# Order tables for the engines' work in even and odd attention steps, with the value products in two bursts

## The edit

Each engine's work in a step follows tables now, one entry for even and one for odd steps. TensorE has 16 score products in an order of its own for each parity (`S` for the maxima, `T` by key), and the other work stands at one of 17 places between them. All four value rounds of a pair lie in the even step: rounds 1 and 3 in front of its sixth product, rounds 2 and 0 behind its last one; the odd step has none. ScalarE's, VectorE's and GpSimd's other work is put at other places among the eight, in most cases in front of the place's exponential or reduction where it stood behind it. The `w13` loads go from four (steps 57 to 60, two experts each) to six with semaphores of their own (steps 56 to 61), and two of the loads of sorted rows go from steps 49 and 50 to 40 and 44. The arithmetic of every instruction stays as it was.

```diff
@@ -49,6 +49,15 @@
 MASKED = -3.0e38
 SCALE = float(L) ** -0.5
 FIRST, LAST = -7, STEPS + 4
+W13_AT = {56: (0, 1), 57: (1, 2), 58: (2, 3), 59: (3, 4), 60: (4, 6), 61: (6, 7)}
+W13_PART = {e: k for k, es in enumerate(W13_AT.values()) for e in range(*es)}
+TENSOR_ORDER = ('STSTSTSTSSSTTTST', 'STTSSSTTSTTSSTST')
+MAX_T_AT, PROJECT_AT, YT_AT, LATENT_AT, SUMS_AT, OUT_AT = ((4, 1), ((8, 16), (2, 9)), (12, 15), (13, 10),
+                                                           (1, 8), (1, 16))
+VALUES_AT = {(0, 5): ((1, True, False), (3, False, False)),
+             (0, 16): ((2, False, False), (0, False, True))}
+MAX_LOW_AT, OUT_ADD_AT, ROPE_AT, SUMS_USED_AT = (4, 1), (1, 8), ((5, 8), (2, 8)), 5
+MAX_HIGH_AT, Y_COPY_AT, YT_COPY_AT, HIGH_K_AT, HIGH_Q_AT = (0, 0), (1, 8), 4, ((4, 6), (5, 6)), (6, 7)
 XL, XV = 5, 3
 XW = ETABLE // XL
 KH, KL, QH, QL = range(4)
...
-            WORK = {(0, -1): (add_q, 1, 1), (0, 1): (low_k, 1, 1), (1, 1): (add_k, 0, 0), (1, 2): (low_q, 1, 0),
-                    (2, -1): (low_q, 1, 1), (2, 0): (add_k, 0, 1), (3, -1): (add_q, 0, 0), (3, 2): (low_k, 0, 0)}
+            WORK = {(0, -1): (add_q, 1, 1),
+                    (0, 1): (low_k, 1, 1),
+                    (1, -1): (low_q, 1, 0),
+                    (2, -1): (low_q, 1, 1),
+                    (2, 0): (add_k, 0, 0),
+                    (2, 3): (add_k, 0, 1),
+                    (3, -1): (add_q, 0, 0),
+                    (3, 1): (low_k, 0, 0)}
 
...
-            ROWS_AT, W13_AT, W2_AT = {49: 3, 50: 4, 51: 0, 53: 1, 55: 2}, {57: (0, 2), 58: (2, 4), 59: (4, 6), 60: (6, 7)}, 62
+                act.dma_start(w13[:, es, :], d["w13"][:, es, :]).then_inc(w13_in[W13_PART[es.start]], 16)
+
...
+                    pair = values_of(n)
+                    if (n % 2, i) == Y_COPY_AT and pair is not None:
+                        act.wait_ge(pv_done, pair + 1)
+                        if pair:
+                            act.wait_ge(z_ready, pair)
...
                 last.then_inc(ye_ready, 1)
 
+            def scores(m, i):
+
+                b = i % 2
+                q = QT - 1 - key_tile(b, i // 2)
+                w = max(P * (q + 1), 2 * P)
+                k = 8 * m + i
+                if i == 0:
+                    pe.wait_ge(filled[m % SLOTS], 48 * (m // SLOTS + 1))
+                if k >= SBANKS:
+                    pe.wait_ge(s_max, k - SBANKS + 1)
+                nc.tensor.matmul(S[k % SBANKS][:, 0:w], KQ[0:KROWS, 1, m % SLOTS, T * b + P * q:T * b + P * (q + 1)],
+                                 KQ[0:KROWS, 0, m % SLOTS, T * b:T * b + w], start=True, stop=True).then_inc(s_ready, 1)
+
+            def scores_by_key(n, i):
+
+                b = i % 2
+                j = key_tile(b, i // 2)
+                q0 = min(P * j, T - 2 * P)
+                k = 8 * n + i
+                if k == 0:
+                    pe.wait_ge(ones_set, 1)
+                if i == 0:
+                    pe.wait_ge(mx_in[n % 2], 32 * (n // 2 + 1))
+                if k >= 2:
+                    pe.wait_ge(exp_done, k - 1)
+                nc.tensor.matmul(ST[b][:, 0:T - q0], KQ[0:SROWS, 0, n % SLOTS, T * b + P * j:T * b + P * (j + 1)],
+                                 KQ[0:SROWS, 1, n % SLOTS, T * b + q0:T * (b + 1)], start=True, stop=True
+                                 ).then_inc(st_ready, 1)
+
             for n in range(FIRST, LAST):
                 G, part = chunk(n)
                 if n == STEPS:
...
                     x_transpose(1)
                     hidden(0)
-                for slot in range(QT):
-                    if 0 <= n + 2 < STEPS:
-                        m = n + 2
-                        for b in range(2):
-                            q = QT - 1 - key_tile(b, slot)
-                            w = max(P * (q + 1), 2 * P)
-                            k = 8 * m + 2 * slot + b
-                            if slot == 0 and b == 0:
-                                pe.wait_ge(filled[m % SLOTS], 48 * (m // SLOTS + 1))
-                            if k >= SBANKS:
-                                pe.wait_ge(s_max, k - SBANKS + 1)
-                            nc.tensor.matmul(S[k % SBANKS][:, 0:w],
-                                             KQ[0:KROWS, 1, m % SLOTS, T * b + P * q:T * b + P * (q + 1)],
-                                             KQ[0:KROWS, 0, m % SLOTS, T * b:T * b + w],
-                                             start=True, stop=True).then_inc(s_ready, 1)
-                    if 0 <= n < STEPS:
-                        for b in range(2):
-                            j = key_tile(b, slot)
-                            q0 = min(P * j, T - 2 * P)
-                            k = 8 * n + 2 * slot + b
-                            if n == 0 and slot == 0 and b == 0:
-                                pe.wait_ge(ones_set, 1)
-                            if slot == 0 and b == 0:
-                                pe.wait_ge(mx_in[n % 2], 32 * (n // 2 + 1))
-                            if k >= 2:
-                                pe.wait_ge(exp_done, k - 1)
-                            nc.tensor.matmul(ST[b][:, 0:T - q0],
-                                             KQ[0:SROWS, 0, n % SLOTS, T * b + P * j:T * b + P * (j + 1)],
-                                             KQ[0:SROWS, 1, n % SLOTS, T * b + q0:T * (b + 1)],
-                                             start=True, stop=True).then_inc(st_ready, 1)
+                kinds = TENSOR_ORDER[n % 2]
+                for at in range(len(kinds) + 1):
                     m = n + 1
-                    if slot == 0 and 0 <= m < STEPS:
...
@@ -1407,14 +1425,15 @@
                         last.then_inc(out_ready, 1)
                         issued["o"] += 1
                     pair = values_of(n)
-                    if (n % 2, slot) == (0, 1) and pair is not None:
-                        value_round(pair, 2, True, False)
-                    if (n % 2, slot) == (0, 3) and pair is not None:
-                        value_round(pair, 3, False, False)
-                    if (n % 2, slot) == (1, 0) and pair is not None:
-                        value_round(pair, 1, False, False)
-                    if (n % 2, slot) == (1, 2) and pair is not None:
-                        value_round(pair, 0, False, True)
+                    if (n % 2, at) in VALUES_AT and pair is not None:
+                        for j, first, final in VALUES_AT[n % 2, at]:
+                            value_round(pair, j, first, final)
+                    if at < len(kinds):
+                        i = kinds[:at].count(kinds[at])
+                        if kinds[at] == "S" and 0 <= n + 2 < STEPS:
+                            scores(n + 2, i)
+                        if kinds[at] == "T" and 0 <= n < STEPS:
+                            scores_by_key(n, i)
 
             x_transpose(2)
...
 
                 if e == 0:
-                    dve.wait_ge(w13_in, 16 * 4)
                     for m in range(STEPS - HG, STEPS):
                         dve.wait_ge(filled[m % SLOTS], 48 * (m // SLOTS + 1))
+                dve.wait_ge(w13_in[W13_PART[e]], 16)
                 nc.vector.tensor_copy(w13H[:, e, :], w13[:, e, :]).then_inc(w_high, 1)
                 dve.wait_ge(w_high, e + 1)
...
+                for i in range(9):
                     if (n, i) in SPLIT:
                         split_expert(SPLIT[n, i])
                     if n in (STEPS + 1, STEPS + 2) and i == 0:
                         low_xT(n - STEPS - 1)
-                    if 0 <= n + 2 < STEPS:
+                    m = n + 1
+                    if i == MAX_LOW_AT[n % 2] and 0 <= m < STEPS:
+                        dve.wait_ge(mxT_high, m + 1)
+                        nc.vector.tensor_tensor(mxT[:, m % 2, 1, :], MXT, mxT[:, m % 2, 0, :].bitcast(F32),
+                                                ALU.subtract).then_inc(mxT_copied, 1)
+                    pair, f = out_part(n)
+                    if i == OUT_ADD_AT[n % 2] and pair is not None:
+                        dve.wait_ge(out_ready, 2 * pair + f + 1)
+                        dve.wait_ge(xres_in, 16 * (pair + 1))
+                        rows = xres[:, QT * f:QT * (f + 1), :].rearrange("p t c -> p (t c)")
+                        nc.vector.tensor_tensor(rows, rows, M[:], ALU.add).then_inc(o_added, 1)
+                    for ab in range(2):
+                        if i == ROPE_AT[n % 2][ab] and live(G):
...
```

More of the change, by code:

```diff
@@ L953, in attention @@
     xres_in = sem("xres_in")
-    mixed_out, w13_in, w2_in = sem("mixed_out"), sem("w13_in"), sem("w2_in")
+    mixed_out, w2_in = sem("mixed_out"), sem("w2_in")
+    w13_in = [sem(f"w13_in{k}") for k in range(len(W13_AT))]
     xs_in = [sem(f"xs_in{i}") for i in range(XL)]
@@ L1145, in load_w13 @@
                     act.wait_ge(ql_ready, 2 * GROUPS - 2)
-                act.dma_start(w13[:, es, :], d["w13"][:, es, :]).then_inc(w13_in, 16)
```

(112 more changed lines are left out.)

## What the kernel has to compute

```python
xn = layernorm(x)
q, k, v = split(xn @ c_attn_w.T + c_attn_b)              # 16 heads of width 8
q_lat, k_lat = rope(q @ q2l_w.T + q2l_b), rope(k @ kv2l_w.T + kv2l_b)   # width 32
att = softmax(causal((q_lat @ wqk_w.T + wqk_b) @ k_lat.T * 32 ** -0.5))
y = (att @ v_lat) @ l2o_w.T + l2o_b
x + y @ cproj_w.T + cproj_b + shared_and_routed_experts(xn)   # experts: silu(x w1) * (x w3), w2, I = 352
```

## Where the time went without the edit

| what | value |
| --- | --- |
| median of 3 runs | 677.81 us (672.98 to 679.07) |
| profiled execution: its time, its span | 674.74 us, 673.0 us |
| TensorE busy over the span | 592.2 us (88%), mean granted clock 0.938 |
| VectorE, ScalarE, GpSimd busy | 481.3, 363.7, 367.9 us |
| steps between 160 and 550 us, by the transposes of row maxima | 59 in 390 us, 6.6 us each |
| chain of the work that ended last, by engine | TensorE 40%, VectorE 11%, issue 9%, GpSimd 8%, ScalarE 6%, DMA 4% |

### Profiler output for the unedited kernel

The page is one execution under the profiler, slowest core; times in us unless marked ns, Lnnn a source line. Parts: engine busy times, 40 slices in busy tenths (PEclk is TensorE's granted clock), DMA queues, the critical chain, the costliest instruction groups (busy, mean ns, idle before and its releaser), DMA issues.

```text
span 673.0 us, 13026 instructions
## 1 busy us (share of the span) xinstructions
PE 592.2 (88%) x3642; PEld 405.0 (60%) x3642; DVE 481.3 (72%) x1707; ACT 363.7 (54%) x905; POOL 367.9 (55%) x473
## 2 busy tenths in 40 slices
PE   5679999378999899999999999999999798899994
PEld 5558777136555555555555555555556454699993
DVE  4468674258888888878888777888876558577773
ACT  5774343115676676666676666766766445422330
POOL 4000768655666666655756756666663123077775
PEclk9799999657899999999999999999999968999997
DMA  9415964465767766757876676867887872033332
GB/s 310 155 63 168 267 209 160 117 149 124 173 154 182 168 146 159 173 128 174 202 162 146 156 158 158 197 151 159 198 179 183 203 180 85 32 28 34 33 35 26
DMA packets 52404, 99.02 MB, mean 147 GB/s; under 512 B 7120, under 2 KB 28496, under 8 KB 52208
## 3 DMA queue, kind: packets, MB, share of 16 engines
q1 hardware_dynamic: 33488, 68.34, 44.1%
q10 hardware_dynamic: 11472, 22.30, 10.7%
q0 software_dynamic: 7376, 7.55, 6.3%
HBM read 27.45 MB, written 19.87 MB: 70 GB/s over the span
## 4 chain that ended last, share of the span: by engine, by line
PE 40%; DVE 11%; issue 9%; POOL 8%; ACT 6%; DMA 4%; SPq 1%; ACTq 1%; DVEq 0%; POOLq 0%
PE bank L1351 10%; PE bank L1366 9%; PE bank L1252 9%; POOL out L1092 8%; DVE scratch L1503 6%; PE bank L1389 4%; PE bank L1268 3%; DMA KQ<-mxT 2%; PE bank L1398 2%; ACT prob L1183 2%; DVE tk L1461 2%; DMA KQ<-dkq 2%; DVE tq L1461 2%; ACT dkq L1209 2%; ACT tq L1213 1%
## 5 line engine op out<-in xcount | busy, mean ns | idle before, releaser
L1183 ACT ACTIVATE prob<-bank 128x512 f32<-128x512 f32 (+3 forms) x512 | 206.9, 436 | 138.3 <-PE bank L1366 134.1
L1503 DVE CUSTOM_DVE_ANT_0 scratch<-bank,late 128x512 bf16<-128x512 f32 (+3 forms) x512 | 229.4, 484 | 59.7 <-PE bank L1351 59.0
L1081 POOL TENSOR_SCALAR_AFFINE_SELECT prob<-prob 128x256 f32<-128x256 f32 x256 | 106.0, 414 | 173.1 <-ACT prob L1183 173.0
L1351 PE MATMUL bank<-KQ 96*128 96x256 f32 (+2 forms) x512 | 169.4, 405 | 16.0 <-DVE mx L1503 13.0
L1366 PE MATMUL bank<-KQ 98*128 98x256 f32 (+2 forms) x512 | 144.7, 353 | 13.9 <-ACT prob L1183 9.4
L1351 PEld LDWEIGHTS bank<-KQ 96*128 96x128 f32 x512 | 89.0, 199 | 109.1 <-DVE mx L1503 80.7
L1366 PEld LDWEIGHTS bank<-KQ 98*128 98x128 f32 x512 | 94.8, 197 | 41.2 <-ACT prob L1183 28.4
L1252 PE MATMUL bank<-prob,v_all 128*9 128x256 f32 (+3 forms) x1024 | 95.4, 447 | 0.2 <-ACT ysb L1196 0.2
L1092 POOL DMA_INDIRECT out<-ye,token x38 | 59.2, 1557 | 33.2 <-issue 18.3
L1268 PE MATMUL bank<-stk,wl 96*128 96x512 f32 x120 | 53.9, 449 | 15.1 <-PEq L273 7.9
L340 POOL DMA_INDIRECT sorted_x<-xn,pos x32 | 32.6, 1018 | 51.7 <-DVEq L794 42.9
(11 more groups left out here) (172 smaller groups left out, 954.4 us busy)
## 6 DMA issues: line engine op xcount, KB each, us to landing
KQ<-dkq SPq DMA_DIRECT2D x192, 256.0 KB, 3.9
stk<-latent ACTq DMA_DIRECT2D x42, 256.0 KB, 4.5
latent<-qkH SPq DMA_DIRECT2D x8, 512.0 KB, 2.8
latent<-qkL SPq DMA_DIRECT2D x8, 512.0 KB, 4.0
x<-in_x SPq DMA_DIRECT2D x12, 256.0 KB, 5.4
sorted_x<-pad_sb POOLq DMA_DIRECT2D x10, 260.0 KB, 5.2
w<-in_w ACTq DMA_DIRECT2D x3, 704.0 KB, 9.4
out<-x SPq DMA_DIRECT2D x8, 256.0 KB, 2.4
```

What stands on the lines that cost most here:

```text
L1081: nc.gpsimd.affine_select(out=diag, in_=diag, compare_op=ALU.is_ge, fill=0.0, base=0, pattern=[[0, 2], [1, P]], channel_multiplier=-1).the ...
L1183: nc.scalar.activation(prob[:, n % 4, cell, at:at + PW[j]], ST[i % 2][:, lo - q0:T - q0], ACT.Exp, scale=SCALE).then_inc(exp_done, 1)
L1351: nc.tensor.matmul(S[k % SBANKS][:, 0:w], KQ[0:KROWS, 1, m % SLOTS, T * b + P * q:T * b + P * (q + 1)], KQ[0:KROWS, 0, m % SLOTS, T * b:T ...
L1503: nc.vector.tensor_tensor_reduce(scratch[:, i % 2, 0:w], S[k % SBANKS][:, 0:w], mask[:, T - w:T], 1.0, MASKED, ALU.add, ALU.max, mx[:, m % ...
```

## A guess before measuring

The prediction took TensorE to set the end through the attention. From 678 us it took 19 us for fewer turns to the value products, added 5 us for step borders and took 4 us for smaller loads: 660 us, range 642 to 677 us.

## On the chip

New time over old: 1.0133, so slower.

The changed kernel takes 686.41 us (median of 10 runs, 677.47 to 690.65), the kernel before 676.21 us (10 runs, 670.34 to 679.07): a ratio of 1.0133 (95% interval 1.0085 to 1.018), slower by about 10 us. Some executions of any kernel run in a slower state, three of the ten of the changed kernel among them, and ratios here are taken without these. The profiled execution has a span of 684.2 us where it was 673.0 us, at a mean granted clock of 0.928 where it was 0.938.

A forecast was written before the change was run, and what follows sets the result against it.

The forecast's parts named there:

- A pair of steps goes from 13.2 to 12.6 us: Attention steps: even step about 7.2 us, odd one 5.4 us, so 0.6 us saved in each of 32 pairs, 19 us.
- The turns: TensorE's value products: two bursts instead of four in a pair of steps should save up to 0.4 us of a pair.
- VectorE as the bound of the odd step: Odd attention steps: VectorE's 5.4 us of work, not TensorE's 4.7 us, was to set the step's length.
- Moving the other work to the places in front: Attention steps: work moved to earlier places should let VectorE catch up during the bursts of value products.
- 5 us lost at the borders of the steps: Attention step borders: a loss of 5 us, since three banks of scores don't cover a burst of 1.5 us.
- Smaller loads near the end: Expert loads near the end: half the size should give back some 4 us of a 7.53 us wait on one store.
- The way to the other side: VectorE and ScalarE run dry in bursts, TensorE waits in odd steps: 13.5 us a pair, about 688 us; slower by over 1%: 0.12.
- 660 us in sum: Whole kernel: forecast time of 660 us, range 642 to 677 us; faster by over 1% given 0.72.

## Afterwards

### Why the prediction was wrong

The main cause: one of the moved pieces of work heads a chain over two DMAs, and the change put it later. In even steps VectorE's subtraction of the row maxima went from behind the second reduction to behind the fourth. SyncE's store of the maxima then starts 2.6 us after their transpose instead of 1.2 us, and the refill of a slot of `KQ`, next in the same queue, as much later. TensorE's score products sat idle 14.9 us for refills where it had been 3.0 us, each time at the start of an even step, and behind the longer of these stalls TensorE ran at the lower clock. With the subtraction alone put back behind the second reduction, the kernel took 664.9 us instead of 686.4 us and that idle time fell to 0.5 us.

- *A pair of steps goes from 13.2 to 12.6 us, 19 us in all, by two turns fewer to the value products, with an even step of 7.2 us bound by TensorE and an odd one of 5.4 us bound by VectorE.* The turns held: two bursts of 1.05 and 1.48 us stand where four rounds took 2.91 us, 0.38 us of a pair, forecast up to 0.4. VectorE as the bound of the odd step did not. With the subtraction put back, the odd step takes 4.5 us at the median, and in one of 4.60 us TensorE is busy for 4.52 and VectorE for 4.02; the even step takes 7.2 us undisturbed and 7.7 us at the median. The two errors nearly cancel (12.3 us a pair, 12.8 us before, medians), which is luck. Of the 19 us, the profiled executions show less: from the first transpose of row maxima to the last, 411.1 us in the kernel before, 403.5 us with the subtraction put back, 396.5 us with the old loads beside it, and 420.6 us in the changed kernel.
- *Moving the other work to the places in front lets VectorE catch up during the bursts, with 5 us lost at the borders of the steps.* This step failed, and it decided the outcome. It took the moved work to come earlier, where in even steps the subtraction came later by two reductions, and it put the price of that at nothing: the forecast has VectorE's busy time in it (a subtraction is 0.27 us of it) and not what waits for each piece. VectorE's own time was not short; what came late was the start of a refill of 768 KB, whose parts land 3.1 to 8.3 us after their issue and which is awaited two steps later. The loss was 21.5 us, by putting that place back.
- *Smaller loads near the end give back 4 us.* Not seen: with the subtraction put back and the loads as before, 661.6 us against 664.9 us with the spread loads, with overlapping intervals. The one store that the 4 us were read from did land sooner (4.73 us with the spread loads, 6.61 us with the old ones, 7.53 us before), but in the profiled execution with the spread loads a refill of 6.46 us stands in the chain beside one of the moved loads.
- *The way to the other side: VectorE and ScalarE run dry in the bursts and TensorE waits for them in the odd step, 688 us.* The time came near by luck; the reason was another. In the changed kernel TensorE has no idle stretch over 0.15 us in the odd steps 9 to 55. With the bursts taken apart into four rounds (and the subtraction put back) the kernel was slower, 690.0 us. With the first burst moved behind the next two score products (and the subtraction left late) it took 694.9 us: the burst covers ScalarE's first exponential, and TensorE's products by key sat idle 24.2 us for exponentials instead of 8.5 us.
- *660 us in sum.* With the subtraction put back the change takes 664.9 us. The sum lacked one term, with the sign of a loss; the terms that it had are of the right size only in part, as said above.

What stays open. In the old order the same late subtraction cost only about 8 us (683.4 us against 675.2), with longer waits for the stores of maxima and not for refills; and with the first burst moved and the subtraction left late, the idle time for refills was 0.6 us. So a late subtraction makes TensorE wait for refills only in some orders; that it does where the faster pair leaves the refill less room is argued, not shown. Of the 21.5 us, the part that is the lower clock was not measured by itself: between 160 and 560 us the granted clock was 0.50 for 30.7 us in the changed kernel and for 17.1 us with the subtraction put back, which at half the clock is at most 6.8 us (an estimate from these two times). And what the bursts, the order of the products and the rest of the moved work bring one by one is not shown, since no run has one of them alone.

### What to carry to other kernels

Before an instruction is moved within a step, follow who waits for it, over the DMA queues too: a 0.27 us subtraction headed a path of a store and a 768 KB refill behind it on one queue, and two reductions' delay of it cost 21.5 us. The place of such a head should be kept or made earlier when all else is rearranged, and the slack of what hangs on it be read from the trace (issue to landing, and landing to use). When a rearrangement saves the expected work and the time still rises, look first for a line of the chain of the work that ended last that was small before: here `KQ<-dkq`, 2% to 12%. And read the bound of each step from who waits there, not from sums of busy time: VectorE's 5.4 us of work a step hardly made TensorE wait in the new order (1.5 us in all for its reductions).

### What the runs showed of the hardware

- A store of 4 KB behind 768 KB of refill on the same queue took 7.00 us to land, and with the refill put ahead of the stores throughout, the kernel took 710.7 us instead of 686.4 us.
- A refill's landing goes with the load of the DMA engines: in the changed kernel the 45 refill transfers that landed within 3.5 us met a mean share of 0.66, the 16 that took 7 us or more one of 0.99. The one of 7.81 us fell in a stretch with a share of 1.02, at 241 GB/s.
- An idle stretch of 2.55 us on TensorE was followed by a granted clock of 0.50, and a burst of values took 1.90 us instead of 1.05 us. The waits of 1.52, 1.61, 1.88, 1.90 and 3.89 us in the same run have such a stretch in them or behind them as well; three waits of 0.18 to 0.75 us have none.
